# A vision tower's last steps reordered: VectorE's final residual sum ahead of the gate, GpSimd's output bias one step later

## What was changed

`residual_last` goes ahead of `gate_first` in VectorE's list. `bias_last` leaves the end of GpSimd's list; the bias of an image is now added one step later, in stage F, behind `deviation_first` and ahead of the second `causal_c`. Nothing is computed otherwise.

```diff
                 def bias_last(st):
 
-                    k = st.slot(DE, QUAD)
-                    wait_ready(pool, st, "xn2_ready", DE)
+                    k = st.slot(F, QUAD)
+                    wait_ready(pool, st, "xn2_ready", F)
                     nc.gpsimd.tensor_tensor(flat(h2[:, k]), flat(h2[:, k]), w128[0:TB, C128["wpb"]], ALU.add
                                             ).then_inc(sem["h2b_ready"], 1)
...
                     if full[NEXT]:
                         deviation_first(st)
+                    if full[F]:
+                        bias_last(st)
                     if full[C]:
                         causal_c(st, 1)
...
                     if full[C]:
                         causal_c(st, 3)
-                    if full[DE]:
-                        bias_last(st)
...
                     if full[DE]:
                         convolve(st)
                         gate_in(st)
-                        gate_first(st)
                     if full[F]:
                         residual_last(st)
+                    if full[DE]:
+                        gate_first(st)
```

## What the kernel has to compute

```python
h = tok(x)                                            # 64 x 196 x 192
h = h + attn(layernorm(h)) @ w_proj + b_proj          # 12 heads
n = layernorm(h)
gate = softmax(relu(n @ Wg1 + bg1) @ Wg2 + bg2)       # 3 experts; the best two are kept and
                                                      # their values go through a softmax: w_e
q, k = split(n @ Wqk + bqk)                           # 3 experts x 64
q[0] = conv3(q[0]) + conv_b                           # along the tokens
ys[e] = softmax(mask(q[e] @ k[e].T / 8)) @ (n @ Wv[e] + bv[e])
out = h + (ys * w_e) @ Wp + bp                        # bp: output bias; h + ...: final residual sum
```

## Baseline

| what | value |
|---|---|
| time, median of 3 runs | 1812.65 us (1804.63 to 1819.7) |
| profiled execution: time / span | 1815.0 us / 1813.3 us |
| granted TensorE clock, mean | 0.972 |
| TensorE matmul / weight load busy | 1705.5 us (94%) / 1462.9 us (81%) |
| VectorE busy | 1258.7 us (69%) |
| ScalarE / GpSimd busy | 836.5 us (46%) / 866.4 us (48%) |
| share of the chain that ended last | TensorE 71%, VectorE 7%, "issue" 4%, DMA 2%, ScalarE 2%, GpSimd 1% |

### Profiler output for the unedited kernel

The page is one execution under the profiler, slowest core; times in us unless marked ns, Lnnn a source line. Parts: engine busy times, 40 slices in busy tenths (PEclk is TensorE's granted clock), DMA queues, the critical chain, the costliest instruction groups (busy, mean ns, idle before and its releaser), DMA issues.

```text
span 1813.3 us, 46697 instructions
## 1 busy us (share of the span) xinstructions
PE 1705.5 (94%) x16884; PEld 1462.9 (81%) x16884; DVE 1258.7 (69%) x4071; ACT 836.5 (46%) x1985; POOL 866.4 (48%) x2190
## 2 busy tenths in 40 slices
PE   6999758999999999999999999999999999999986
PEld 6999646888888888888888888888888888888875
DVE  6411235777777778877777777777787777777753
ACT  0000024555555555555555555555555555555541
POOL 2000024555555555555555555555555555555531
PEclk9999868999999999999999999999999999999986
DMA  8777412222222222222222222222122222222100
GB/s 294 249 254 256 156 51 55 62 62 62 62 55 59 59 59 58 58 57 62 62 62 62 62 62 60 55 62 59 54 56 59 62 62 63 62 62 62 53 11 11
DMA packets 149102, 144.93 MB, mean 80 GB/s; under 512 B 19856, under 2 KB 143760, under 8 KB 144528
## 3 DMA queue, kind: packets, MB, share of 16 engines
q1 hardware_dynamic: 134736, 132.40, 24.8%
q10 hardware_dynamic: 14144, 9.64, 1.6%
HBM read 64.00 MB, written 19.27 MB: 46 GB/s over the span
## 4 chain that ended last, share of the span: by engine, by line
PE 71%; DVE 7%; issue 4%; SPq 2%; ACT 2%; DMA 2%; POOL 1%; DVEq 0%; POOLq 0%; ACTq 0%
PE Z L778 19%; PE W L778 17%; PE X L778 13%; PE Y L778 9%; PE W L851 5%; PE W L774 3%; PE W L927 3%; SPq L605 2%; PE Z L774 1%; DVE mxb L1289 1%; DMA ha<-h_tokens 1%; DVE qksum L1303 1%; DVE stat L1264 1%; PE W L1031 1%; ACT probs L1124 1%
## 5 line engine op out<-in xcount | busy, mean ns | idle before, releaser
L1289 DVE TENSOR_REDUCE mxb<-X 98x5 f32<-98x490 f32 (+1 forms) x512 | 291.2, 610 | 83.7 <-PE X L778 83.2
L1124 ACT ACTIVATE probs<-Y 98x490 f32<-98x490 f32 (+1 forms) x512 | 243.4, 526 | 197.6 <-PE Y L778 197.4
L669 POOL TENSOR_SCALAR_AFFINE_SELECT probs<-probs 98x294 f32<-98x294 f32 x512 | 260.3, 532 | 0.0
L666 POOL TENSOR_TENSOR hold<-mhalf 98x1 f32<-98x1 f32 x320 | 62.6, 196 | 277.4 <-ACT probs L1124 232.8
L1323 DVE TENSOR_SCALAR conv_t<-fq,convs 64x196 f32<-64x196 f32 x64 | 56.9, 889 | 196.5 <-ACT fq L1110 196.5
L778 PE MATMUL Z<-xnT,tables 128*96 128x196 f32 (+1 forms) x1024 | 163.5, 347 | 0.8 <-ACT xnT L1107 0.7
L646 POOL TENSOR_TENSOR rstd<-vare,mhalf 98x2 f32<-98x2 f32 x64 | 45.3, 708 | 238.4 <-DVE vare L1272 237.1
L778 PE MATMUL Y<-qstack,kstack 99*98 99x196 bf16 (+1 forms) x1536 | 145.9, 231 | 12.6 <-DMA qstack<-mT 6.7
L778 PE MATMUL X<-maskn,ident 98*98 98x294 bf16 (+2 forms) x704 | 139.6, 287 | 13.3 <-DVE mxb L1289 6.7
L322 PE MATMUL Y<-weff,xts 128*128 128x192 f32 x768 | 132.2, 329 | 15.4 <-DVE weff L397 15.4
L778 PE MATMUL X<-kstack,qstack 96*98 96x196 bf16 (+1 forms) x1536 | 142.6, 229 | 0.0
(11 more groups left out here) (158 smaller groups left out, 4056.3 us busy)
## 6 DMA issues: line engine op xcount, KB each, us to landing
qstack<-parts SPq DMA_DIRECT2D x384, 73.5 KB, 2.7
kstack<-parts SPq DMA_DIRECT2D x384, 73.5 KB, 2.7
xts<-xt SPq DMA_DIRECT2D x24, 1152.0 KB, 5.5
ha<-h_tokens SPq DMA_DIRECT2D x64, 147.0 KB
hr<-h_tokens SPq DMA_DIRECT2D x64, 147.0 KB
out<-res SPq DMA_DIRECT2D x64, 147.0 KB
h_tokens<-hos ACTq DMA_DIRECT2D x96, 96.0 KB, 3.7
xts<-xe SPq DMA_DIRECT2D x8, 1152.0 KB, 5.5
```

What stands on the lines that cost most here:

```text
L666: nc.gpsimd.tensor_tensor(hold[:, n:n + 1], mhalf[:, 0:1], mhalf[:, 1:2], ALU.subtract)
L669: nc.gpsimd.affine_select(out=own_blocks, in_=own_blocks, compare_op=ALU.is_ge, fill=0.0, base=0, pattern=[[0, E], [1, TB]], channel_multi ...
L1124: nc.scalar.activation(probs[:, g, bank, 0:USED[bank]], Y[0:TB, bank, 0:USED[bank]], ACT.Exp).then_inc(sem["cexp"], 1)
L1289: nc.vector.tensor_reduce(mxb[:, g, 5 * bank:5 * bank + blocks], X[0:TB, bank, 0:blocks * TB].rearrange("p (n j) -> p n j", n=blocks), AX_ ...
```

## Expected

The prediction took TensorE to bound the kernel from about 230 us on. Of the 0.32 us won at `y1`, about 0.12 us would stay in some 62 steps, 7 us: 1805 us, range 1793 to 1816.

## Measured

The kernel needs nearly the same time, 0.35% less.

| what | before | after |
|---|---|---|
| time, median of 20 runs each | 1811.91 us (1804.63 to 1819.7) | 1805.99 us (1797.88 to 1812.07) |
| ratio, 95% interval | 1 | 0.9965 (0.995 to 0.9979) |
| span of the profiled execution | 1813.3 us | 1806.7 us |
| granted TensorE clock in it | 0.972 | 0.972 |
| VectorE busy | 1258.7 us | 1205.4 us |

The kernel is 5.9 us faster. For the last row the start of `y1` was read from the timeline in all 64 steps, and the median taken of the 51 intervals between the ramps. 0.10 us in each of some 62 steps make 6 us: the gain is a steady one in every step. The 58 steps from the third start of `y1` on take 1361.5 us together, in place of 1368.3 us.

A forecast was written before the change was run, and what follows sets the result against it.

The forecast's parts named there:

- 0.12 us were forecast: At `max_e` and `e2`: a gain of 0.10 to 0.14 us per step; some 62 full steps at 0.12 us make 7 us.
- `y1`, TensorE's first piece of a step, loses its wait: At a step's end, `y1` waits 0.32 us for `residual_last` to give its PSUM bank back; this wait goes.
- two reasons: Why `residual_last` comes earlier: gate operations no longer stand ahead, and GpSimd's bias addition leaves, freeing some 0.65 us of VectorE.
- most of it is given back: At `e2`: it needs the split maxima, which hang on `max_e`, so it gains only 0.10 to 0.14 us of 0.32.
- TensorE idles the rest away ahead of `y2` or `e2`: TensorE, after `y1`: what `e2` does not gain of the 0.32 us becomes idle time before `y2` or `e2`.
- the one real gap: TensorE is nearly never idle; its only real gap is the 0.32 us wait of `y1` where a step ends.
- `residual_last`, the final residual sum, ends 1.3 us ahead of the end of the scores: VectorE at a step's end: `residual_last` ends near 1011.8 in place of 1013.31, far ahead of the scores' end at 1013.09.
- all 0.32 us would make 1793 us: At `e2`: if the maxima do not hold it back, the whole 0.32 us per step stays, giving 1793 us.
- GpSimd loses nothing by the addition's new place: On GpSimd: the moved bias addition falls into its wait for the second exponential, at no cost.
- The way to be slower: VectorE's top-two gate operations held 0.65 us, maxima 0.28 us late net per step: 1830 us; slower by over 1%: 0.08.

## Review

### Why the prediction was right, and which of its terms were off

It forecast 1805 us, 1793 to 1816; 1805.99 us was measured, and the mechanism that it named is the one that the runs show.

**Main cause.** `max_e`, VectorE's first piece of a step, takes the maxima of the mixture's scores; TensorE's `e2` transposes what GpSimd splits from them, and `y2` transposes what VectorE makes right behind `max_e`. `max_e` starts 0.11 us earlier behind the mixture's scores (0.03 us in place of 0.14 us), and each of some 62 steps shortens by 0.10 us (median 23.50 to 23.40 us, where 0.12 us were forecast): about 6 us. This is shown by delay: with VectorE's order changed and a useless reduction put ahead of `max_e`, `y1` stayed free of any wait, and the step was 23.50 us again with `max_e` 0.14 us late and 23.60 us with 0.24 us; the latter kernel took 1817.48 us beside 1813.04 us of the kernel before. The kernel with 0.14 us took 1805.78 us beside the same 1813.04 us, though its regular step is that of before: its trace is 6.2 us shorter from the last three steps on, at a higher granted clock (0.87 in place of 0.80), and 3.5 us shorter by fewer long steps ahead of them, for a reason that stays open.

**That `y1`, TensorE's first piece of a step, loses its wait.** Right: 0.32 us before, none after. The prediction gave two reasons for it and added them up. The runs show that each alone suffices: the new order alone took 1803.98 us and the moved bias addition alone 1806.43 us, beside 1814.41 us of before.

**That most of it is given back, since `e2` hangs on `max_e`.** Right. From the end of the scores to the start of `e2` it was 2.95 us before and is 2.86 us after. With the maxima over a quarter of the columns, which takes 0.69 us from `max_e`, nothing was given back and the kernel took 1789.58 us beside 1814.41 us.

**That TensorE idles the rest away ahead of `y2` or `e2`.** Only in small part. The new wait is 0.06 us, at `y2`; the larger part is that `y2` no longer overlaps with the piece ahead of it (0.53 us in the chain in place of 0.36 us). The wait at `e2` was there before the change, 0.07 us, and is 0.08 us now. So the wait of `y1` was not the one real gap, as the prediction had it: the small one at `e2` is the trace's own sign that `max_e` held TensorE before the change already. With the split of the maxima cut to one part the wait at `e2` went, that at `y2` stayed, and the time was 1795.07 us: `e2` is the later of the two waits, and with it gone `y2` sets the step.

**That `residual_last`, the final residual sum, ends 1.3 us ahead of the end of the scores, by 0.65 us of freed time.** Mis-sized. Two convolution operations, not one, became shorter: the first from 0.92 to 0.51 us, the second from 1.06 to 0.48 us, together about 1.0 us. With the order changed and the bias addition left in place they were as long as before (0.92 and 1.06 us), so it is the addition's old place that made them long. The sum ends 1.77 us ahead of the end of the scores (1008.83 beside 1010.60). The slip cost the forecast nothing, since `max_e` has to wait for the scores either way: VectorE now idles 0.95 us there.

**Why the order counted at all.** The prediction saw in it only that the gate no longer stands ahead of the sum. It also brings VectorE to `max_e` 0.11 us sooner, though its work is the same: the sum fills the wait between the gate's product and the reduction that needs it (0.33 us from start to start in place of 0.44 us).

**That all 0.32 us would make 1793 us, if the maxima did not hold `e2`.** Mis-sized: 1789.58 us were reached with a short `max_e`, and the step became 0.39 us shorter, not 0.32 us. The wait that `e2` had before the change goes as well, and `e2` then takes 0.18 us in the chain in place of 0.25 us.

**That GpSimd loses nothing by the addition's new place.** Right: it waited there 1.46 us for ScalarE's second exponential, and with the addition ahead of that wait 0.60 us are left of it.

**The way to be slower: that the top-two gate operations are held by the moved addition for 0.65 us.** It did not come, and the trace says why. This is the bias addition in its new place, in the changed kernel's timeline:

```profile
1016.42 1.00 POOL L698 TENSOR_TENSOR h<-h,w 98x384 f32<-98x384 f32 x1
...
1016.94 0.15 DVE L1376 TENSOR_REDUCE gs<-gate 98x2 f32<-98x6 f32 x1
...
1017.13 0.17 DVE L1378 RECIPROCAL gs<-gs 98x2 f32<-98x2 f32 x1
1017.33 0.17 DVE L1380 TENSOR_TENSOR gate<-gate,gs 98x6 f32<-98x6 f32 x1
```

The reduction and the reciprocal run beside it for 0.15 and 0.17 us, as they did without it. The convolution's second operation, beside the same addition, took 1.06 us and ended 0.22 us behind its end; in four of its 64 steps nothing of GpSimd ran beside it, and there it took 0.41 us. The Trainium skill, "SBUF — State Buffer", section "Who interferes with whom", says that a VectorE instruction with two SBUF inputs contends with a GpSimd instruction that reads SBUF, the one issued second being blocked until the first is done, and that one with at most one SBUF input, outside the modes with two ports, does not contend. For these operations the trace agrees: the held one has two inputs in SBUF, the two that were not held have one. It does not agree everywhere: beside a select of GpSimd, which reads SBUF too and went on for 0.27 us, the convolution's second operation took 0.48 us, and not the 0.68 us of the wait and its own 0.41 us. The convolution's first operation has one tensor input and was held all the same; whether it runs in a mode with two ports, no run here shows.

The first gate operation with two inputs starts only at 1017.33, 0.09 us ahead of the addition's end. Its median over all steps is 166 ns; in 10 of 64 steps it took over 0.2 us, at most 0.46 us. So the operations with two inputs come just late enough. That is read from the trace; no run put the addition later.

### What to carry to other kernels

When an engine waits for a freed bank, look for the next thing in its list that hangs on the engine which frees the bank. A wait that is taken away is worth only as much as that next chain moves, here 0.10 us of 0.32. Where two edits both bring an engine in time for the same event, they don't add up. Try each alone, and put independent work between an operation and the one that needs its result.

### What was not expected

- The first convolution operation fell from 0.92 to 0.51 us although before the change its row overlapped with GpSimd's two selects for most of its time and with the bias addition only at its end (it ran from 1009.04 to 1009.96, the addition from 1009.80). With nothing of GpSimd beside it, it takes 0.37 us. Over the steps it ends 0.13 us behind the second of the two selects before, and 0.11 us behind the first of them after (medians). Why it lets the second one go first only with the addition behind it, no run here shows; the spans of GpSimd are rough.
- The times of one kernel differ by 0.8%, and they go with the granted clock of TensorE. Of the 20 runs of the changed kernel, those with a mean clock of 0.971 or 0.972 took 1808 to 1812 us, and those with 0.977 or 0.978 took 1798 to 1803 us. In the traces the clock falls to half (1.2 in place of 2.4 GHz) only ahead of 304 us and behind 1719 us, where the kernel goes over from the tokens to the pipeline and where the pipeline drains; between them it is 1.0 in all eight. So a change of 6 us is smaller than what the clock makes there from one execution to the next, and the steps in the middle are the better measure.
